# Graph attention kernel: order of gathers, lists, attention and norms of the last four pairs

**Trace summary.** How to read it: one execution, slowest core, us unless ns; L and a number is a source line. 1 busy time by engine, 2 the same in 40 slices (tenths; PEclk the granted TensorE clock), 3 DMA queues, 4 the chain that set the end, 5 groups by cost and what they waited for, 6 DMA issues and landing times.

```text
span 1154.7 us, 17647 instructions
## 1 busy us (share of the span) xinstructions
PE 849.0 (74%) x4400; PEld 619.5 (54%) x4400; DVE 712.1 (62%) x3443; ACT 594.0 (51%) x1746; POOL 654.2 (57%) x663
## 2 busy tenths in 40 slices
PE   2785797787877787787778778786345278888886
PEld 0452254455455454565455555455345278888786
DVE  7234457656764667657764777766623766666675
ACT  2772356766676667666666656765433122221221
POOL 1000543444345457574557777777776777777773
PEclk9886568888888878878887887876576586666777
DMA  9999999999999999999999999992122233333331
GB/s 297 417 340 368 408 400 402 405 382 399 407 386 399 386 399 401 393 388 372 408 405 389 382 377 386 402 347 46 40 46 60 43 72 71 69 72 72 72 77 45
DMA packets 86432, 324.21 MB, mean 281 GB/s; under 512 B 16862, under 2 KB 41793, under 8 KB 53568
## 3 DMA queue, kind: packets, MB, share of 16 engines
q1 hardware_dynamic: 49328, 277.65, 60.9%
q0 software_dynamic: 20544, 37.49, 12.6%
q10 hardware_dynamic: 16464, 7.98, 2.7%
HBM read 316.02 MB, written 12.85 MB: 285 GB/s over the span
## 4 chain that ended last, share of the span: by engine, by line
PE 24%; DMA 22%; POOL 20%; issue 12%; ACT 11%; DVE 8%; SPq 2%; ACTq 1%; POOLq 0%; DVEq 0%
DMA ring<-adj 21%; PE ps_code L1044 10%; POOL shared L575 8%; POOL ring L575 7%; PE ps_sum L974 3%; PE ps_sum L979 3%; POOL shared L542 2%; ACT shared L728 2%; POOL ring L561 1%; PE ps_sum L970 1%; ACT shared L665 1%; PE ps_h L934 1%; ACT code_sb L691 1%; ACT turned_dist L784 1%; PE ps_sum L976 1%
## 5 line engine op out<-in xcount | busy, mean ns | idle before, releaser
L542 POOL DMA_INDIRECT shared<-table,idx_all x320 | 320.6, 1002 | 374.2 <-DVE idx_all L1730 281.5
L1044 PE MATMUL ps_code<-ring,fold_w 128*128 128x512 fp8e5 x1024 | 346.3, 471 | 104.5 <-DMA ring<-adj 96.2
L1044 PEld LDWEIGHTS ps_code<-ring,fold_w 128*128 128x128 fp8e5 x1024 | 105.3, 115 | 244.1 <-issue 200.4
L561 POOL DMA_INDIRECT early_buf<-table,idx_all x96 | 107.2, 1117 | 34.5 <-issue 27.1
L1675 DVE COPY keys<-ps_h 128x2 f32<-128x2 f32 x32 | 5.1, 160 | 193.1 <-PE ps_h L1003 193.1
L575 POOL DMA_INDIRECT shared<-table,idx_all x100 | 99.7, 997 | 34.5 <-issue 34.5
L575 POOL DMA_INDIRECT ring<-table,idx_all x88 | 85.4, 970 | 26.8 <-issue 26.8
L705 ACT ACTIVATE pick<-shared 128x1024 f32<-128x1024 uint8 x64 | 67.1, 1048 | 62.1 <-PE ps_sum L979 62.1
L979 PE MATMUL ps_sum<-shared,pick 128*128 128x128 f32 x384 | 75.5, 330 | 26.1 <-ACT shared L738 26.1
L713 ACT ACTIVATE score<-score 128x34 f32<-128x34 f32 (+3 forms) x64 | 17.2, 269 | 148.0 <-DVE score L1311 147.7
L954 PEld LDWEIGHTS ps_move<-prob,pick 128*128 128x128 f32 x512 | 80.1, 232 | 24.5 <-DVE prob L1345 18.8
(11 more groups left out here) (224 smaller groups left out, 2003.3 us busy)
## 6 DMA issues: line engine op xcount, KB each, us to landing
ring<-adj SPq DMA_DIRECT2D x256, 1024.0 KB
shared<-table,idx_all POOLq DMA_INDIRECT x420, 2.6
table<-tab ACTq DMA_DIRECT2D x16, 264.0 KB, 15.1
out<-x_sb SPq DMA_DIRECT2D x32, 128.0 KB, 2.0
table<-tab ACTq DMA_DIRECT2D x27, 132.0 KB, 10.0
ring<-table,idx_all POOLq DMA_INDIRECT x124, 2.6
early_buf<-table,idx_all POOLq DMA_INDIRECT x96
table<-tab SPq DMA_DIRECT2D x5, 132.0 KB, 2.1
```

What stands on the lines that cost most here:

```text
L542: nc.gpsimd.indirect_dma_start(to, None, tables[0][0:N, :], bass.IndirectOffsetOnAxis(ap=idx_all[:, 2 * m + s, k:k + 1], axis=0), bounds_c ...
L561: nc.gpsimd.indirect_dma_start(early_rows(e)[:, k, t, :], None, tables[1][0:seen * 2 * P, :], bass.IndirectOffsetOnAxis(ap=idx_all[:, p.fi ...
L1044: done = nc.tensor.matmul(ps_code[:, s, :], fold_w[:, fold, :], ring8[:, slot, k, :, 0], start=(fold == 0), stop=(fold == FOLDS - 1))
```

**Timings so far.**

| what | value |
|---|---|
| median of 3 runs | 1159.72 us |
| the profiled execution's own time | 1156.41 us |
| its span | 1154.7 us |
| PE / DVE / ACT / POOL busy | 849.0 / 712.1 / 594.0 / 654.2 us |
| first-layer gathers (L542) | 320, mean 1002 ns |
| early and last-quad gathers (L561) | 96 into early_buf, mean 1117 ns; the others into ring |
| last-layer gathers (L575) | 188, mean about 985 ns |

**Computes.**

```python
h = jnp.maximum(_layernorm(x, axis=-1), 0.0)
x = x + _L0_gnn_ref(h, adj, L0_gnn_weight, L0_gnn_weight_a1, L0_gnn_weight_a2)
h = jnp.maximum(_layernorm(x, axis=-1), 0.0)
x = x + _L1_gnn_ref(h, adj, L1_gnn_W, L1_gnn_a)
# inside _L0_gnn_ref (xx is h):
h = jnp.matmul(xx, weight)
e = jax.nn.leaky_relu(jnp.matmul(h, weight_a1) + jnp.matmul(h, weight_a2).T, negative_slope=ALPHA)
attention = jax.nn.softmax(jnp.where(adj_hat > 0, e, -jnp.inf), axis=-1)
h_prime = jnp.matmul(attention, h)
# _L1_gnn_ref is the same with 4 heads of 32 columns each
```

**Modification.** On GpSimd, pair 29's first-layer gathers come ahead of the first two tiles of the last quads, and pairs 30 and 31 directly behind those; the other ten tiles follow. On VectorE the lists of pair 31, the packing of pairs 30 and 31, the attention of pair 28 and the norm of pair 27 are one interleaved sequence, and the norm of a pair is done inside the next pair's attention. The early pass 11 is no longer summed there but together with the last quads behind the branch. ScalarE's and TensorE's orders follow; for pair 28 the weighing goes from VectorE to ScalarE. The flag is summed and copied earlier, before the norm of pair 31.

```diff
@@ -583,11 +583,11 @@
                     e = at_step[m + LAG - 1]
                     gather_early(e, range(passes[e].tiles))
             last = [(e, t) for e in range(stream, len(passes)) for t in range(0, QUAD, 2)]
-            for m in range(NG - LAG + 1, NG):
-                j, t = last.pop(0)
-                gather_early(j, (t, t + 1))
-                gather_first(m)
-            for j, t in last:
+            gather_first(NG - 3)
+            gather_early(last[0][0], (last[0][1], last[0][1] + 1))
+            gather_first(NG - 2)
+            gather_first(NG - 1)
+            for j, t in last[1:]:
                 gather_early(j, (t, t + 1))
             for g in range(seen_pairs(stream), NG):
                 pool.wait_ge(table1_stored[g], 16)
@@ -837,33 +837,32 @@
             act.wait_ge(empty_row_stored, 32)
             for g in range(1, NG):
                 stream_step(g, g % 2, False, g + 1 < NG)
-            residual(0, NG - LAG - 1, 1)
-            early_exps(stream - 1)
+            a = NG - LAG
             distances(NG - 2)
+            exps(0, a)
             store_picks(NG - 2)
+            residual(0, a - 1, (a - 1) % 2)
             note_lists(NG - 1)
             distances(NG - 1)
+            weigh(a)
             store_picks(NG - 1)
-            deviations(NG - LAG - 1)
-            for a in range(NG - LAG, NG):
-
+            weigh_packed(a)
+            deviations(a - 1)
+            load_picks(a + 1, a + 1, (a + 1) % 2, True)
+            relu_pair(a - 1, a - 1, a + 1)
+            copy_ht(a - 1)
+            copy_table(a - 1, a - 1)
+            for a in range(NG - LAG + 1, NG):
+                residual(0, a - 1, (a - 1) % 2)
+                deviations(a - 1)
                 exps(0, a)
-                if a > NG - LAG + 1:
-                    copy_ht(a - 3)
-                    copy_table(a - 3, a - 3)
+                relu_pair(a - 1, a - 1, a + 1)
                 if a + 1 < NG:
                     load_picks(a + 1, a + 1, (a + 1) % 2, True)
-                if a > NG - LAG:
-                    residual(0, a - 1, (a - 1) % 2)
-                    relu_pair(a - 2, a - 2, a)
-                    deviations(a - 1)
-            copy_ht(NG - 3)
-            copy_table(NG - 3, NG - 3)
+                copy_ht(a - 1)
+                copy_table(a - 1, a - 1)
             residual(0, NG - 1, 1)
-            relu_pair(NG - 2, NG - 2, NG)
             deviations(NG - 1)
-            copy_ht(NG - 2)
-            copy_table(NG - 2, NG - 2)
             relu_pair(NG - 1, NG - 1, NG + 1)
             copy_ht(NG - 1)
             copy_table(NG - 1, NG - 1)
@@ -892,7 +891,7 @@
                             nc.scalar.activation(d_score, d_score, ACT.Exp, bias=d_top[:, 0:1])\
                                 .then_inc(d_exps_ready, 1)
             with act.Else():
-                for e in range(stream, len(passes)):
+                for e in range(stream - 1, len(passes)):
@@ -1089,25 +1088,27 @@
 
             for g in range(1, NG):
                 stream_step(g, g % 2, False, g + 1 < NG)
-            send_back(NG - LAG, (NG - LAG) % 2, 1)
+            a = NG - LAG
+            send_back(a, a % 2, 1)
             owner_info(NG - 2)
+            send_probs(a, a % 2, 1)
             spans(NG - 1)
             owner_info(NG - 1)
-            for a in range(NG - LAG, NG):
+            sum_rows(0, a)
+            turn(a - 1)
+            project(1, a - 1)
+            for a in range(NG - LAG + 1, NG):
+                if a == NG - 1:
+                    pe.wait_ge(flag_in, 1)
+                    nc.tensor.matmul(ps_flag, ones_f[:, 0:1], any_flag[:, :], start=True, stop=True)\
+                        .then_inc(flag_summed, 1)
+                send_back(a, a % 2, 1)
                 send_probs(a, a % 2, 1)
-                if a + 1 < NG:
-                    send_back(a + 1, (a + 1) % 2, 1)
                 sum_rows(0, a)
-                if a > NG - LAG:
-                    turn(a - 2)
-                    project(1, a - 2)
-            turn(NG - 2)
-            project(1, NG - 2)
+                turn(a - 1)
+                project(1, a - 1)
             turn(NG - 1)
             project(1, NG - 1)
-            pe.wait_ge(flag_in, 1)
-            nc.tensor.matmul(ps_flag, ones_f[:, 0:1], any_flag[:, :], start=True, stop=True)\
-                .then_inc(flag_summed, 1)
 
             pe.wait_ge(flag_ready, 1)
             dense = pe.value_load(dense_flag[0:1, 0:1])
@@ -1886,75 +1887,83 @@
                 if attending:
                     packed_weights(0, a, after)
 
-            def list_pair(lists):
-
+            def last_lists():
+
+                a = NG - LAG
+                lists, packs = Listing(NG - 1, 1), Packing(NG - 2)
+                put_back(0, a)
+                add_direct(a)
                 lists.split_first()
                 lists.rest_after(0)
+                packs.take_spans()
+                packs.take_ends()
                 lists.split_rest(1)
+                after = add_packed(0, a)
                 lists.rest_after(1)
+                after = leaky(0, a, after)
                 lists.split_rest(2)
+                after = mask(0, a, after)
                 lists.rest_after(2)
+                packs.map_pick()
                 lists.keys_of_found()
+                after = row_max(0, a, after)
                 lists.note_left()
                 lists.candidates()
+                minus_max(0, a, after)
                 lists.find_self()
+                packs.take_info()
                 lists.drop_self()
+                packs.ranks()
                 lists.first_keys()
+                packs.places()
                 lists.early_keys()
-                lists.second_keys()
+                packs.own_keys()
                 lists.later_candidates()
+                packs.packed_keys()
                 lists.later_keys()
+                packs.packed_indices()
                 lists.other_candidates()
+                after = row_total(0, a)
                 lists.more_keys()
+                after = invert(0, after)
                 lists.other_keys()
-
-            def last_lists():
-
-                packs = Packing(NG - 2)
+                normalise(0, a, after)
+                norm, packs = Norm(a - 1), Packing(NG - 1)
+                norm.stats()
+                norm.aggregate()
                 packs.take_spans()
                 packs.take_ends()
                 packs.map_pick()
+                packed_weights(0, a, place_probs(0, a))
                 packs.take_info()
-                list_pair(Listing(NG - 1, 1))
-                for m in range(NG - 2, NG):
-                    if m == NG - 1:
-                        packs = Packing(m)
-                        packs.take_spans()
-                        packs.take_ends()
-                        packs.map_pick()
-                        packs.take_info()
-                    packs.ranks()
-                    packs.places()
-                    packs.own_keys()
-                    packs.packed_keys()
-                    packs.packed_indices()
-
-            def last_attention(a, last_norm):
-
-
+                packs.ranks()
+                packs.places()
+                packs.own_keys()
+                packs.packed_keys()
+                packs.packed_indices()
+                norm.invert_std()
+                norm.shifts()
+
+            def last_attention(a):
+
+                put_back(0, a)
+                add_direct(a)
+                norm = Norm(a - 1)
+                norm.stats()
+                norm.aggregate()
                 after = add_packed(0, a)
                 after = leaky(0, a, after)
                 after = mask(0, a, after)
                 after = row_max(0, a, after)
                 minus_max(0, a, after)
+                norm.invert_std()
+                norm.shifts()
                 after = row_total(0, a)
                 after = invert(0, after)
                 normalise(0, a, after)
                 weigh_direct(a)
-                if a > NG - LAG:
-                    last_norm.invert_std()
-                    last_norm.shifts()
                 packed_weights(0, a, place_probs(0, a))
-                if a + 1 < NG:
-                    put_back(0, a + 1)
-                    add_direct(a + 1)
                 weigh_packed(a)
-                norm = last_norm
-                if a > NG - LAG:
-                    norm = Norm(a - 1)
-                    norm.stats()
-                    norm.aggregate()
-                return norm
 
             dve.wait_ge(consts_ready, N_CONSTS)
             for s in range(2):
@@ -1965,26 +1974,9 @@
                 other_found(0, 0, s)
             for g in range(1, NG):
                 stream_step(g)
-            summed = Early(stream - 1)
-            put_back(0, NG - LAG)
-            add_direct(NG - LAG)
-            summed.add_rows()
-            summed.add_own()
-            summed.leaky()
```

(27 more changed lines are left out.)

**Forecast.** Behind the adjacency stream GpSimd's row of indirect gathers was taken to set the time, so only its two holes could be won: 1.58 and 2.77 us, sum 4.35 us, giving 1155.3 us, range 1151.5 to 1159.5.

**Effect.** The edit saved 0.57% of the run time.

| | before | changed |
|---|---|---|
| median | 1159.72 us | 1153.84 us |
| lowest to highest (7 runs each) | 1157.25 to 1164.82 us | 1151.28 to 1156.23 us |
| ratio, 95% interval | | 0.9943 [0.9918, 0.9967] |
| the profiled execution, its time and span | 1156.41, 1154.7 us | 1152.26, 1150.5 us |
| DVE / ACT / POOL busy | 712.1 / 594.0 / 654.2 us | 707.9 / 597.3 / 652.4 us |

The medians are 5.9 us apart, the two traces 4.2 us. Timed again later, the changed kernel had a median of 1155.39 us and a ratio of 0.9964 [0.9943, 0.9984]. The two intervals overlap from 0.9943 to 0.9967, that is a gain of 3.8 to 6.6 us.

A forecast was written before the change was run, and what follows sets the result against it.

The forecast's parts named there:

- First hole: GpSimd's 1.88 us wait for a table store before the first quad gather; pair 29's gathers close it, gain 1.58 us.
- Pair 31's chain: Pair 31's rows land near 852 us and its table store by about 880 us, before GpSimd is through at about 890.
- Second hole: GpSimd's 4.35 us before the last-layer gathers; at most 1.58 us for flag and branch stays, gain 2.77 us.
- Pair 31's gathers: On GpSimd, start near 837 us; need indices ready at 825.6 us before and pair 28's sum, brought to about 830 us.
- VectorE's 4.10 us wait for pass 11's rows: VectorE's wait for the moved quad's rows; removing it wins nothing by itself, as VectorE is off the path.
- The stretch behind the last gather: From last gather to end of the kernel; the forecast sum has no term for it, VectorE being called off the path.
- slack of 13 us: VectorE behind the branch: about 4 us more work there, yet 13 us slack remains before the first last-layer sum is needed.
- The strongest way to the other side: Pair 28's sum comes only at 850 us, GpSimd stands 13 us, kernel about 1168 us; slower by over 0.5%: chance 0.05.

**Why the prediction was right, and which of its terms were not.**

The forecast was 1155.3 us. Measured were 1153.84 us, and 1155.39 us when the changed kernel was timed again; the forecast gain of 4.35 us lies inside both intervals. What was to close the two holes in GpSimd's row came about, but the nearness of the sum is in part luck: one gain was larger than forecast, and a loss that the sum did not have ate most of the difference.

**The main cause.** Behind the adjacency stream GpSimd's row of indirect gathers sets when the last layer can begin, and the change closes the two holes in it (waits of 1.88 and 4.35 us, where two gathers are usually 0.30 us apart). From the end of the gathers of pass 11 (the last early quad) to the first last-layer gather it is 93.0 us in the one trace of before and 86.9 us in both traces of the changed kernel. With six quad gathers left out of the changed kernel (and so out of its result) the median fell by 7.3 us, for 7.8 us of gathers. In that kernel's traced execution, the slowest of its six, the part of the kernel behind pass 11 was only 2.1 to 2.9 us shorter than in the changed kernel's traces: the start of the last layer came 6.2 us sooner, and the rest took 3.4 to 4.1 us longer.

**Both halves are needed.** With the new order of the gathers alone this stretch took 89.4 us, since GpSimd stood 2.05 us for pair 28's sum; the kernel's ratio was 0.9997 [0.9976, 1.0018]. With everything but the new order (the interleaved, or woven, order of the other engines' work kept) it took 88.7 us, and the ratio was 0.9990 [0.9971, 1.0010]. Both intervals lie above that of the changed kernel's first timing, 0.9918 to 0.9967, and overlap with that of its second, 0.9943 to 0.9984.

**First hole, forecast 1.58 us: right.** The 1.88 us wait for a table store are the usual 0.30 us now, because pair 29's gathers stand there.

**Pair 31's chain, forecast to bring its table store by about 880 us, before GpSimd is through with the quads at about 890: right.** GpSimd's queue passed the wait for that store at 880.7 us, and the last quad gather ended at 889.40 us.

**Second hole, forecast 2.77 us: mis-sized, by the overlap.** The prediction kept up to 1.58 us on the path for reading the flag and branching. They do take that time when nothing else is left to run: before, the queue of GpSimd passed the wait at 894.64 us, loaded the flag for 0.50 us and started the next gather at 896.20 us, 1.58 us behind the store's end, and with the old order of the gathers in the changed kernel it was 1.58 us again. But the queue runs ahead of the gathers. In the changed kernel it loaded the flag at 880.87 us, with six quad gathers still to start, so the first gather behind the branch starts 0.30 us after the end of the one ahead of it, and the whole 4.05 us were won. The rest of the 6.1 us, about 0.5 us, is the row of 66 gathers between the holes itself, 86.3 instead of 86.8 us; a gather of 1.74 us in it, which stood beside VectorE's wide multiply for pass 11, is gone in the new one.

**Pair 31's gathers, forecast to start near 837 us and to find pair 28's sum done at about 830 us: right.** They started at 836.91 us, and the sum ended at 829.26 us. The woven order of VectorE, ScalarE and TensorE, with pair 28's weighing on ScalarE, is what does it: pair 28's sum ends 22.1 us after pair 27's, against 32.8 us before, and 22.2 us with everything but the new order of the gathers.

**VectorE's 4.10 us wait for pass 11's rows, forecast to be worth nothing by itself: right.** With that quad moved behind the branch and the gathers in the new order, but no weaving, pair 28's sum came 33.7 us after pair 27's, no earlier than before. In place of the 4.10 us VectorE stood 7.25 us for pair 27's result, and later 3.21 us for two table loads of ScalarE (1.28 us each), which its work for pass 11 had covered before. The Trainium skill, "ScalarE: Activation LUTs", section "What ACT_TABLE_LOAD costs", gives about 1283 ns for the load, as the trace does, and 1380 ns of drain on top; here the next activation starts 1.30 us after the load's start (837.60 to 838.90), so the measurement shows no such drain, and decides.

**The stretch behind the last gather, taken as unchanged: wrong.** It grew from 17.4 us to 19.5 and 19.9 us in the two traces and gave 2.0 to 2.5 us back. That is why the forecast came out near the measured time although GpSimd won 6.1 us up to the branch and not 4.35. The step that failed is taking VectorE, and TensorE with it, as off the path to the end, so that the sum has no term for this stretch. Their slack of 13 us was for the first buffer, and it held: no last-layer gather stood longer than 0.31 us. But at the end they lag. Before, the chain that ended last runs from the very last gather; in the changed kernel it leaves GpSimd's row 10.2 us ahead of the last gather (10.0 in the second trace) and goes on over VectorE and TensorE.

The 2.0 us of the first trace are the sum of three parts: the last pair's first matmuls start 4.56 us after the last gather instead of 3.92, that pair's first 35 matmuls take 6.66 instead of 6.14 us (mean granted clock 0.55 instead of 0.60), and the last eight take 2.05 instead of 1.13 us (granted clock 0.50, which is 1.2 GHz, instead of 1.00, 2.4 GHz). So some 1.4 us go with TensorE's lower granted clock. Whether VectorE's extra work behind the branch is behind the rest, or behind the clock, is not settled. With the quad's attention put ahead of the branch the stretch was 17.6 us, but of the 1.8 us so won 1.2 came from a higher clock (0.69) over the 35 matmuls, and the median did not fall. With that work behind the branch and no weaving it was 16.5 us, where GpSimd began the last layer 94.4 us behind pass 11 and not 86.9. The executions scatter by more than this.

**The strongest way to the other side, pair 28's sum at 850 us, did not come about in the changed kernel.** The kind of wait is real: with the new order and no weaving GpSimd stood 7.94 us for that sum.

**What to carry to other kernels.**

When one engine issues without a pause, list the holes in its row; their sum is about what reordering can win, and the trace of one hole tells who must be earlier. Look at the instruction queue beside the engine: what it does while work is still outstanding, a flag load and a branch here, cost nothing in this trace. Then look at the chain of the end: 6.1 us won in the row were 4 us at the end of the trace, as the engines behind it lagged. Reordering that engine's work moves the deadlines of the others, so look up when each buffer it now wants sooner comes free: here the new order of the gathers alone traded part of the holes for a wait of 2.05 us. With executions several us apart, judge a change of half a per cent by a stretch of the trace that begins behind the noisy stage, and hold it against the medians.

**What the runs showed of the hardware.**

A gather that runs beside a wide VectorE multiply can take more than twice as long. GpSimd and VectorE of the changed kernel:

```profile
897.88 1.74 DVE L1502 TENSOR_TENSOR ring<-ring,code_rest 128x1536 f32<-128x1536 f32 x1
...
898.31 2.13 POOL L575 DMA_INDIRECT shared<-table,idx_all  x1 [0.30 <-issue]
...
903.18 0.94 POOL L575 DMA_INDIRECT shared<-table,idx_all  x1 [0.30 <-issue]
```

It takes 2.13 us beside the 128x1536 multiply with two inputs in SBUF, and 0.94 us otherwise. Two of the four gathers beside such multiplies took 2.13 us, the other two 1.43 and 1.53 us, so a multiply cost GpSimd's row 0.5 to 1.2 us. The Trainium skill, "SBUF — State Buffer", section "Who interferes with whom", says that a VectorE instruction with two SBUF inputs contends with a GpSimd instruction that reads SBUF. The trace agrees for these multiplies and not for VectorE's 128x512 additions behind them, which have two SBUF inputs too and beside which the gathers took 0.94 us (the one at 903.18 us). What a gather reads then is not shown.

GpSimd's queue goes through waits, loads and branches ahead of its gathers: its last entry for a quad gather was at 872.5 us, that gather's start at 888.40. Loading the flag took it 0.50 us in both kernels. With no gather left to run, the first gather behind the flag and the branch started 1.58 us after the end of the store that it waited for (before), and 1.58 and 1.59 us in the changed kernel with the old order of the gathers and with six gathers fewer; behind a wait with no flag and no branch, at the first hole, it was 0.82 us (804.22 to 805.04). With gathers outstanding the same flag and branch left 0.30 us between two gathers, the gap of any two.
